# Routed experts with their units on the partitions, and two buffers for down and shared weights

## What was changed

The routed gate and up product is turned round: the weights are the stationary operand and the block's tokens the moving one, so that the 256 units of gate and up lie on the partitions in four groups of 128, and the tokens along the free axis. The bias is then a value per partition and is added by ACT in the eviction, now four activations of 128 columns; the product with the row of biases goes. The gated product is in the orientation that the down product reads, so its transposition and the eviction of it (`hid`) go. POOL's multiplication goes into one of two buffers and is placed up to three windows ahead of the down product. The down weights get a second buffer in the space of `xpw_sb`, and are loaded two blocks ahead; the shared weights get one buffer for each expert, the second in the space of `drT` and `bcT`. The three tables are laid out anew without the removed steps: `rgate` has four steps for five, and the gaps differ. The biases are loaded as 128 rows of four values into two buffers.

```diff
 
 RING = BPC + 1
 BY_DVE = ("up", "sdown", "list")
-SIZE = {"y": 1, "w": 1, "hid": 1, "rdown": FT, "tok": 1, "rgate": 1 + G, "s": G, "gate": G, "up": G, "sdown": 1 + SH * FT,
...
-    (6, 1, "tok", 0), (2, 1, "rgate", 0), (1, 1, "tok", 1), (2, 1, "rgate", 1), (2, 1, "tok", 2), (1, 1, "rgate", 2),
-    (2, 1, "tok", 3), (2, 1, "rgate", 3), (1, 1, "gate", 0, 0), (2, 1, "gate", 0, 1), (2, 1, "tok", 4),
...
+    (2, 1, "tok", 9), (2, 1, "rgate", 9), (0, 1, "skip", 3), (2, 1, "sdown", 2), (2, 1, "sdown", 3),
 ]
 
 USUAL = [
-    (0, 1, "tok", 0), (0, 1, "rgate", 0), (0, 1, "hid", 0), (1, 1, "rdown", 0), (1, 1, "y"), (0, 1, "tok", 1),
-    (0, 1, "rgate", 1), (0, 1, "hid", 1), (1, 1, "rdown", 1), (1, 1, "w"), (0, 1, "s", 0), (2, 1, "hid", 2),
...
+    (1, 1, "s", 2), (0, 1, "s", 3), (1, 1, "rgate", 2), (3, 1, "tok", 3), (1, 1, "rgate", 3), (2, 1, "gate", 0, 0),
+    (0, 1, "gate", 0, 1), (2, 1, "tok", 4), (1, 2, "rgate", 4), (0, 1, "skip", 1), (0, 1, "gate", 1, 0),
+    (0, 1, "rdown", 3), (1, 1, "rdown", 4), (0, 1, "gate", 1, 1), (1, 1, "tok", 5), (5, 1, "gelu", 0),
+    (2, 1, "up", 0, 0), (2, 1, "rgate", 5), (1, 1, "tok", 6), (0, 1, "up", 0, 1), (0, 1, "up", 1, 0),
...
@@ -135,9 +129,10 @@
             elif kind != "skip":
                 self.act.setdefault(place, []).append(turn)
                 latest = max(latest, place)
-            if kind == "hid":
-                self.pool.setdefault(max(product, (1, 0)), []).append(turn)
-                product = (q + 1, 0)
+            if kind == "rdown":
+                place = max(product, (at // 3 - 3, 0), (freed.get(turn[1] - 2, -1) + 1, 0))
+                self.pool.setdefault(place, []).append(turn)
+                freed[turn[1]] = q
...
-        wd = sb("wd", [P, FT, DIM])
-        sw = sb("sw", [P, G, F])
-        brow = sb("brow", [1, 2 * F])
+        wd = sb("wd", [P, FT, DIM]), xpw_sb[:].rearrange("p g r -> p (g r)").rearrange("p (k d) -> p k d", k=FT)
+        drbc = sb("drbc", [P, 2, T])
+        sw = sb("sw", [P, G, F]), drbc[:].rearrange("p a t -> p (a t)").rearrange("p (k f) -> p k f", k=G)
+        bcol = sb("bcol", [P, 2, 2 * FT])
...
-        drT = sb("drT", [P, T])
-        bcT = sb("bcT", [2 * NS, T])
+        drT, bcT = drbc[:, 0, :], drbc[:, 1, :]
...
-        hidr = sb("hidr", [P, F])
-        hidrT = sb("hidrT", [P, FT, P])
+        hidr = sb("hidr", [P, 2, FT, P])
...
                 for half, done in enumerate((gate_in, up_in)):
                     sp.dma_start(wgu[:, half], ew[bass.ds(i, 1), :, half * G * F:(half + 1) * G * F]
                                  .rearrange("o p (k f) -> (o p) k f", k=G)).then_inc(done, 16)
-                sp.dma_start(brow[:], ebr[bass.ds(i, 1), :]).then_inc(up_in, 16)
+                sp.dma_start(bcol[:, v % 2, :], ebr[bass.ds(i, 1), :, :].rearrange("o p f -> (o p) f")).then_inc(bias_in[v % 2], 16)
 
             def load_wd(v):
-                sp.dma_start(wd[:], ew[bass.ds(expert(v), 1), :, 2 * G * F:].rearrange("o p (k d) -> (o p) k d", k=FT))\
-                    .then_inc(wd_in, 16)
+                sp.dma_start(wd[v % 2][:], ew[bass.ds(expert(v), 1), :, 2 * G * F:].rearrange("o p (k d) -> (o p) k d", k=FT))\
+                    .then_inc(wd_in[v % 2], 16)
 
             def load_shared(e, half):
-                sp.dma_start(sw[:], ew[E + e, :, half * G * F:(half + 1) * G * F].rearrange("p (k f) -> p k f", k=G))\
-                    .then_inc(sw_in, 16)
+                sp.dma_start(sw[e][:], ew[E + e, :, half * G * F:(half + 1) * G * F].rearrange("p (k f) -> p k f", k=G))\
+                    .then_inc(sw_in[e], 16)
...
-            load_wd(0)
-            load_shared(0, 0)
+            for i in range(2):
+                load_wd(i)
+            for i in range(SH):
+                load_shared(i, 0)
...
-                    if (c, turn) in ORD and block_of(turn, c) + 1 < BLOCKS:
+                    if (c, turn) in ORD and block_of(turn, c) + 2 < BLOCKS:
                         sp.wait_ge(bank_filled, ORD[c, turn] + 1)
-                        load_wd(block_of(turn, c) + 1)
+                        load_wd(block_of(turn, c) + 2)
...
                     e = what[1]
-                    if (c, kind, e) != (CHUNKS - 1, "up", SH - 1):
+                    if (c, kind) != (CHUNKS - 1, "up"):
                         sp.wait_ge(bank_filled, ORD[c, what] + 1)
-                        load_shared((e + 1) % SH, (kind == "up") ^ (e == SH - 1))
+                        load_shared(e, kind == "gate")
...
             def product(v):
                 pool.wait_ge(gelu_done, GELUS[v])
-                if v:
-                    pool.wait_ge(bank_filled, HIDDEN[v - 1] + 1)
-                pool.tensor_tensor(hidr[:], gu[:, v % RING, 0:F], gu[:, v % RING, F:2 * F], ALU.mult)\
-                    .then_inc(product_done, 1)
+                if v > 1:
+                    pool.wait_ge(bank_filled, DOWN[v - 2] + 1)
+                pool.tensor_tensor(hidr[:, v % 2].rearrange("p f t -> p (f t)"), gu[:, v % RING, 0:F],
+                                   gu[:, v % RING, F:2 * F], ALU.mult).then_inc(product_done, 1)
...
                 elif kind == "rgate":
-                    act.activation(gu[:, block_of(turn, c) % RING, :], ffn[:], ACT.Copy).then_inc(bank_freed, 1)
+                    v = block_of(turn, c)
+                    act.wait_ge(bias_in[v % 2], v // 2 * 16 + 16)
+                    if v >= RING:
+                        act.wait_ge(product_done, v - RING + 1)
+                    for f in range(2 * FT):
+                        op = act.activation(gu[:, v % RING, f * P:(f + 1) * P], ffn[:, f * P:(f + 1) * P], ACT.Identity,
+                                            bias=bcol[:, v % 2, f:f + 1])
+                    op.then_inc(bank_freed, 1)
                 elif kind == "rdown":
                     act.wait_ge(yo_out, block_of(turn, c) * 16 + HEAD)
                     act.activation(yo[:], ffn[:], ACT.Copy).then_inc(bank_freed, 1)
-                elif kind == "hid":
-                    act.activation(hidrT[:], ffn[:, 0:F].rearrange("p (f t) -> p f t", f=FT), ACT.Copy)\
-                        .then_inc(bank_freed, 1)
...
                 elif kind == "rgate":
+                    half, f = divmod(k, FT)
+                    if f == 0:
+                        pe.wait_ge(up_in if half else gate_in, block_of(turn, c) * 16 + 16)
+                    for g in range(G):
+                        op = pe.matmul(ffn[:, k * P:(k + 1) * P], wgu[:, half, g, f * P:(f + 1) * P], xgT[:, g, :],
+                                       start=(g == 0), stop=(g == G - 1))
+                elif kind == "rdown":
+                    v = block_of(turn, c)
                     if k == 0:
-                        pe.wait_ge(gate_in, block_of(turn, c) * 16 + 16)
-                        pe.wait_ge(up_in, block_of(turn, c) * 32 + 32)
-                        op = pe.matmul(ffn[:], ones_sb[0:1, :], brow[0:1, :], start=True, stop=False)
-                    else:
-                        op = pe.matmul(ffn[:].rearrange("p (a f) -> p a f", a=2), xgT[:, k - 1, :], wgu[:, :, k - 1, :],
-                                       start=False, stop=last)
-                elif kind == "hid":
-                    pe.wait_ge(product_done, block_of(turn, c) + 1)
-                    for f in range(FT):
-                        op = pe.transpose(ffn[:, f * P:(f + 1) * P], hidr[:, f * P:(f + 1) * P], eye_sb[:])
-                elif kind == "rdown":
-                    if k == 0:
-                        pe.wait_ge(wd_in, block_of(turn, c) * 16 + 16)
-                    op = pe.matmul(ffn[:], hidrT[:, k, :], wd[:, k, :], start=(k == 0), stop=last)
+                        pe.wait_ge(product_done, v + 1)
+                        pe.wait_ge(wd_in[v % 2], v // 2 * 16 + 16)
+                    op = pe.matmul(ffn[:], hidr[:, v % 2, k, :], wd[v % 2][:, k, :], start=(k == 0), stop=last)
...
@@ -1293,8 +1294,8 @@
                     e, f = at
                     if k == 0 and f == 0:
                         pe.wait_ge(xT_in, c * 16 + 16)
-                        pe.wait_ge(sw_in, (c * 2 * SH + (kind == "up") * SH + e + 1) * 16)
-                    op = pe.matmul(ffn[:], sw[:, k, f * P:(f + 1) * P], x0T[:, k, :], start=(k == 0), stop=last)
+                        pe.wait_ge(sw_in[e], (c * 2 + (kind == "up") + 1) * 16)
+                    op = pe.matmul(ffn[:], sw[e][:, k, f * P:(f + 1) * P], x0T[:, k, :], start=(k == 0), stop=last)
...
-        "ebr": np.concatenate([both("rgb", "sgb"), both("rb1", "sb1")], 1),
+        "ebr": np.concatenate([both("rgb", "sgb"), both("rb1", "sb1")], 1).reshape(ITEMS, 2 * FT, P).swapaxes(1, 2),
```

More of the change, by code:

```diff
@@ L59 @@
 BY_DVE = ("up", "sdown", "list")
-SIZE = {"y": 1, "w": 1, "hid": 1, "rdown": FT, "tok": 1, "rgate": 1 + G, "s": G, "gate": G, "up": G, "sdown": 1 + SH * FT,
+SIZE = {"y": 1, "w": 1, "rdown": FT, "tok": 1, "rgate": G, "s": G, "gate": G, "up": G, "sdown": 1 + SH * FT,
```

(68 more changed lines are left out.)

## The program it belongs to

```python
s = scan(xn)        # per channel and state: h = exp(dt*A)*h + dt*b*x ; y = sum(h*c) ; then @ out_proj
def expert(x, g, gb, w1, b1, w2, b2):
    y = gelu(x @ g + gb)
    y = y * (x @ w1 + b1)
    return y @ w2 + b2
ffn = xn + sum(shared experts) + sum(combine[e] * expert_e(xn), best 2 of 16)
out = x + s * silu(ffn)
```

## The kernel as it stood

| | before |
|---|---|
| time, median of 3 | 3394.86 us (3393.84 to 3396.75) |
| profiled execution, time / span | 3395.43 us / 3393.6 us |
| busy: DVE / PE / ACT / POOL | 3078.6 / 2988.5 / 2736.9 / 2646.1 us |
| chain of waits by engine | PE 57%, DVE 17%, issue 9%, ACT 7%, DMA 6%, POOL 4% |
| bias product, L1275 | 160 records (80 products), 90.6 us busy |
| gate and up product, L1277 | 640 records, 319.5 us busy |
| transposition of the product, L1282 | 160 records, 32.3 us busy |
| down product, L1286 | idle before it for the down weights: 31.4 us |
| shared product, L1297 | idle before it for the shared weights: 14.9 us |
| evictions by ACT: gate and up (512 columns), product (256) | 597 and 373 ns |
| wgu / wd / sw loads, issue to landing | 3.8 / 3.9 / 3.6 us |

### Profiler output for the unedited kernel

The page is one execution under the profiler, slowest core; times in us unless marked ns, Lnnn a source line. Parts: engine busy times, 40 slices in busy tenths (PEclk is TensorE's granted clock), DMA queues, the critical chain, the costliest instruction groups (busy, mean ns, idle before and its releaser), DMA issues.

```text
span 3393.6 us, 54600 instructions
## 1 busy us (share of the span) xinstructions
PE 2988.5 (88%) x18212; PEld 2177.1 (64%) x18212; DVE 3078.6 (91%) x3083; ACT 2736.9 (81%) x4795; POOL 2646.1 (78%) x1286
## 2 busy tenths in 40 slices
PE   7948899998999899998999899998999899889850
PEld 4637666676677667776677666776777666666640
DVE  6889999998999899998999899998999899879866
ACT  5858888888889878988888878987898888778751
POOL 1138878897889778987888788987888788778765
PEclk8969999999999999999999999999999999999985
DMA  5653322533353334433353334443353234434379
GB/s 195 241 189 107 106 85 94 168 102 102 112 168 128 106 100 146 149 116 99 120 182 102 103 105 145 148 125 100 122 168 115 93 105 155 134 116 139 94 248 356
DMA packets 188838, 465.47 MB, mean 137 GB/s; under 512 B 19757, under 2 KB 20269, under 8 KB 184339
## 3 DMA queue, kind: packets, MB, share of 16 engines
q1 hardware_dynamic: 177043, 424.29, 38.4%
q0 software_dynamic: 11520, 37.76, 3.4%
HBM read 383.32 MB, written 78.65 MB: 136 GB/s over the span
## 4 chain that ended last, share of the span: by engine, by line
PE 57%; DVE 17%; issue 9%; ACT 7%; DMA 6%; POOL 4%; SPq 1%; DVEq 0%; POOLq 0%; ACTq 0%
PE hT L1322 13%; DVE h L1097 11%; PE hT L1328 9%; PE FP L1277 7%; PE FP L1297 5%; PE hT L1344 5%; PE FP L1328 4%; ACT ch L862 3%; PE FP L1286 3%; PE FP L1304 3%; DMA wd<-in_ew 2%; PE FP L1291 2%; PE FP L1275 2%; POOL dbx L662 2%; ACT dA L856 1%
## 5 line engine op out<-in xcount | busy, mean ns | idle before, releaser
L662 POOL TENSOR_TENSOR dbx<-spl,bbc 128x1024 f32<-128x1024 f32 x1024 | 2405.9, 2369 | 471.4 <-DVE h L1097 448.0
L1097 DVE TENSOR_TENSOR_SCAN h<-dA,state,dbx 128x512 f32<-128x512 f32 x2048 | 2472.6, 1263 | 93.8 <-ACT dA L856 87.7
L856 ACT ACTIVATE dA<-sp,A 128x512 f32<-128x512 f32 x2048 | 1405.9, 688 | 228.8 <-DVE h L1097 222.4
L862 ACT ACTIVATE ch<-hT,cc 128x512 f32<-128x512 f32 x1536 | 1042.9, 679 | 201.7 <-PE hT L1322 90.3
L1322 PE MATMUL hT<-eye_sb,h 128*128 128x128 f32 x6144 | 944.5, 277 | 39.2 <-ACT ch L862 31.0
L1322 PEld LDWEIGHTS hT<-eye_sb,h 128*128 128x128 f32 x6144 | 730.9, 142 | 260.6 <-ACT ch L862 201.1
L1328 PEld LDWEIGHTS hT<-eye_sb,ch 128*128 128x128 f32 x4096 | 475.1, 142 | 363.6 <-ACT ch L862 179.5
L1328 PE MATMUL hT<-eye_sb,ch 128*128 128x128 f32 x4096 | 576.2, 279 | 95.4 <-ACT ch L862 94.5
L1107 DVE SCALAR_TENSOR_TENSOR yacc<-hT,cc,yacc 128x512 f32<-128x512 f32 x504 | 372.2, 739 | 100.3 <-PE hT L1322 98.9
L1344 PE MATMUL hT<-eye_sb,h 128*128 128x128 f32 x2048 | 347.3, 280 | 51.2 <-DVE h L1097 46.7
L1277 PE MATMUL FP<-wgu,xgT 128*128 128x512 f32 x640 | 319.5, 602 | 0.0
(11 more groups left out here) (205 smaller groups left out, 1874.4 us busy)
## 6 DMA issues: line engine op xcount, KB each, us to landing
bbc<-bt_scratch SPq DMA_DIRECT2D x512, 256.0 KB, 3.9
wgu<-in_ew SPq DMA_DIRECT2D x160, 512.0 KB, 3.8
wd<-in_ew SPq DMA_DIRECT2D x80, 512.0 KB, 3.9
y_scratch<-yo SPq DMA_DIRECT2D x80, 256.0 KB, 4.5
sw<-in_ew SPq DMA_DIRECT2D x32, 512.0 KB, 3.6
h<-in_x SPq DMA_DIRECT2D x8, 1024.0 KB, 9.3
spl<-u_scratch SPq DMA_DIRECT2D x32, 256.0 KB, 3.7
sp<-d_scratch SPq DMA_DIRECT2D x32, 256.0 KB, 3.6
```

The lines of the kernel that those rows point to most:

```text
L662: pool.tensor_tensor(dbx[:, k % 2, at, :], spl[:, at, :], bbc[:, k, :].unsqueeze(1).to_broadcast([P, 2, T]), ALU.mult).then_inc(dbx_done, 1)
L856: act.activation(dA[g % 2][:], sp[:, g, :], ACT.Exp, scale=A[:, g, n % NS:n % NS + 1])\
L862: act.activation(ch[:, s - 1, :], hT[0 if s == 3 else s - 1][:], ACT.Copy, scale=cc[:, c * TS + s, q:q + 1]).then_inc(ch_done, 1)
L1097: dve.tensor_tensor_scan(h[:, n % 2, g, :], dA[g % 2][:], dbx[:, n % 2, g, :], state[:, g, begin:begin + 1], ALU.mult, ALU.add).then_inc(s ...
```

## Timing with the edit

New time over old: 1.0084, so slower.

The change made the kernel slower: 3424.32 us (median of 4, 3423.11 to 3425.05) against 3395.81 us for the kernel before beside it, a ratio of 1.0084 (95% interval 1.0066 to 1.0101). Measured again on another chip it took 3423.62 us against 3385.21, a ratio of 1.0106 (1.0086 to 1.0126). The forecast of 3340 us had the wrong sign.

The account below looks back on a forecast made before the run. DVE and PE were taken to share the limit in the loop. Of 145 us of PE work and waits removed, 54 us (30 from six ordinary chunks, 2 first, 22 last) would shorten the run, to 3340 us, range 3308 to 3375.

Parts of the forecast that it names:

- ACT is about even: In ACT's evictions per block: one 512-column eviction of 0.60 us becomes four of 128 columns, one of 0.37 us goes.
- The way to a slower end: ACT's four evictions take longer, delaying exponentials DVE waits for: 0.5 us for each of 80 blocks, 3435 us; slower, chance 0.07.
- PE's work removed: On PE over 80 blocks: some 100 us of bias product and transpositions, plus weight waits of 28.6 and 14.9 us.
- The gain in the last of the eight chunks: Last chunk, where PE has the densest table and 20 of the 80 down products: 22 us saved.
- The gain in ordinary chunks: Six ordinary chunks, DVE busy 341 and PE 339 of 360 us: 5 us saved in each, 30 us in all.
- the gain side: Whole loop: 30 us from six ordinary chunks, 2 from the first, 22 from the last, 54 us in all.

## Looking back

### Why the prediction was wrong

**The main cause.** The loop runs in windows, one state of the scan each, and ACT's order has three places in a window for an eviction; the third is behind the window's last exponential and ahead of the first one of the next. 47 of the 80 evictions of the new gate and up product stand at this third place, where before 9 did; each is four activations with a bias operand, 1.15 us for 0.60. There ACT first waits about 0.4 us for PE, then evicts for about 1.0 us, and only then computes the exponential that DVE's next scan waits for, so the window is 1.44 us longer than the 5.36 us of most. Moving those evictions one place later, behind that exponential, with nothing else altered, took the kernel from 1.0084 and 1.0106 times the time of the kernel before (two measurements) to 0.9974. Cutting the evictions of the kernel before in the same way and putting 39 more of them at that place cost it 66 us, 45 of them in the windows of these evictions.

**The step that failed: "ACT is about even".** The prediction put the new eviction at nothing: it weighed one eviction of 0.60 us against four smaller ones and one of 0.37 us saved, as a sum over the engine. The four occupy 1.15 us, so 0.55 us more against 0.37 saved: only 0.18 us a block worse in sum. What counted was not the sum but where it stands: the eviction that went, of the gated product that is no longer transposed, stood at the third place only 4 times of 80, and the longer one came to stand there 47 times. With the place moved and the eviction one activation, the kernel took 0.9911 of the time before, so place and length together are 58 to 66 us, by the two measurements of the changed kernel. The places could be worked out from the tables of the two kernels, which say in which slot each product ends: the old product of five steps ended in the first or last slot of a window 71 times of 80, the new one of four in the middle one 47 times, and the plan gives a product that ends in the middle slot the third place. The Trainium skill prices the length: its page "ScalarE: Activation LUTs", section "What ACT_TABLE_LOAD costs", gives an activation with a pointer bias as 280 ns plus 0.833 ns an element, with about 93 ns of overlap between neighbours, so an estimate of 1.27 us for the four (4 x 387 less 3 x 93). The trace agrees roughly: 369 ns each, 1.15 us for four.

**The way to a slower end** that the prediction named, ACT's longer evictions delaying the exponentials, had the right engine and wait, with 0.5 us for each of 80 blocks and nothing gained, 3435 us. Its form was off. It was 1.44 us for 47 evictions, of which 0.4 us was a wait for PE's product, not ACT's work; and it was offset by gains elsewhere, so that 3435 came near the measured time is in part luck. It was given too small a chance, 0.07.

**PE's work removed: right.** 145 us of work and waits were foreseen; PE's busy time fell by 98 us, and its waits for down and shared weights, 43.5 us, went to nothing, though for the shared weights most of it came back as another wait: the idle time before the shared product fell only from 19.1 to 15.9 us, as PE now waits there until the bank is evicted. The turned product cost about what the old one did, 324.6 us for 319.5.

**The gain in the last of the eight chunks: right in kind and near in size.** 22 us were foreseen. It became 17.9 us shorter although nine of the late evictions stand in it. With the eviction made short (one activation) and put one place later in ACT's order, behind the exponential, it was 382.9 us, against 409.4 on the same chip for the kernel before with its eviction cut into four copies, which ran as fast as the kernel before (ratio 0.9998): 26.5 us.

**The gain in ordinary chunks: too large.** 5 us for each were foreseen. With the eviction short and moved behind the exponential in the same way they last a mean of 371.5 us, against 370.8 in the kernel before with four copies: nothing. (The first chunk, from which 2 us were foreseen, was 368.0 for 372.8.) More than half the windows already stood at about 5.4 us, with DVE busy from end to end, and there less work on PE has nothing to shorten. PE's 57% of the chain said which engine ended last, not what its work was worth. Part of what DVE no longer waited for the transposed scan came back as its own evictions of the shared products, whose wait for PE rose from 8.3 to 21.8 us. What holds the longer windows was not tested one by one.

So with the loss taken off by one activation and the later place, the gain side measured about 30 us, where 54 were forecast.

### What to carry to other kernels

Where several engines run in lockstep, price an added instruction at its place in the engine's order and not in the engine's sum: ahead of the operation that the busiest engine waits for, the 1.15 us eviction made its window 1.44 us longer, behind that operation 0.24. When a product changes its number of steps, follow where it ends and which place its eviction inherits. And read the lengths of single windows: once most of them stand at the pace of another engine, a share of the chain no longer tells what removing work will bring.

### What the runs showed of the hardware

An eviction of 512 columns from PSUM took ACT 597 ns as a plain copy and 686 ns with a bias operand; cut into four of 128 columns it occupied ACT for 0.79 us as copies (283 ns each) and 1.15 us with bias (369 ns each). Most of what the eviction grew by was thus the bias operand, about 90 ns for each activation, and the rest the cutting.

The time of the kernel before moved between chips, 3395.8, 3384.5 and 3385.2 us, that of the changed one hardly, 3424.3 and 3423.6 us. The former waits for weights and the latter does not; that this is the reason was not tested, and two variants of the changed kernel, without these waits, still spread by 9 and 10 us from run to run on one chip.
